# First stage of a 1-core decoder kernel: two weight pairs decoded before either adapter fold, pair 3 multiplied on its own, and nine unread TensorE products

**Trace summary.** How to read it: one execution, slowest core, us unless ns; L and a number is a source line. 1 busy time by engine, 2 the same in 40 slices (tenths; PEclk the granted TensorE clock), 3 DMA queues, 4 the chain that set the end, 5 groups by cost and what they waited for, 6 DMA issues and landing times.

```text
span 797.1 us, 10361 instructions
## 1 busy us (share of the span) xinstructions
PE 749.5 (94%) x3256; PEld 532.2 (67%) x3256; DVE 561.0 (70%) x1291; ACT 421.3 (53%) x759; POOL 242.4 (30%) x196
## 2 busy tenths in 40 slices
PE   3879999999999999999999999999999699999975
PEld 1335778787888888888888888888776334444433
DVE  5988776557798567637647665773246889999983
ACT  8793763564765345345426435441123367777651
POOL 0001121032354343343343333331112234444441
PEclk9999999999999999999999999999999989999997
DMA  7464220002323113202301310202052446666301
GB/s 201 160 232 151 61 72 1 1 14 79 106 75 112 39 41 80 92 14 83 103 14 46 110 57 14 80 13 74 1 132 66 100 126 159 162 170 172 94 27 41
DMA packets 31286, 67.27 MB, mean 84 GB/s; under 512 B 4800, under 2 KB 5184, under 8 KB 31232
## 3 DMA queue, kind: packets, MB, share of 16 engines
q1 hardware_dynamic: 31232, 66.60, 28.3%
HBM read 45.61 MB, written 4.19 MB: 62 GB/s over the span
## 4 chain that ended last, share of the span: by engine, by line
PE 67%; issue 13%; POOL 8%; DVE 8%; ACT 3%; DMA 1%; SPq 0%; POOLq 0%; DVEq 0%; ACTq 0%
PE ps L674 20%; PE ps L676 19%; PE ps L675 19%; POOL pn L1127 4%; PE ps L645 3%; POOL en L1076 2%; POOL pw L857 1%; DMA lb<-in_lora_attn_b 1%; PE ps L464 1%; PE ps L463 1%; PE ps L700 1%; PE ps L905 1%; DVE stats L535 1%; DVE piece_d L394 1%; DVE piece_c L390 1%
## 5 line engine op out<-in xcount | busy, mean ns | idle before, releaser
L674 PE MATMUL ps<-x_hi,w_hi 128*128 128x512 f32 x448 | 176.3, 393 | 0.2 <-POOL w_lo L525 0.2
L676 PE MATMUL ps<-x_hi,w_lo 128*128 128x512 f32 x448 | 174.7, 390 | 0.0
L675 PE MATMUL ps<-x_lo,w_hi 128*128 128x512 f32 x448 | 174.3, 389 | 0.0
L790 POOL TENSOR_TENSOR h_lo<-hf,h_hi 128x512 fp32r<-128x512 f32 x56 | 74.0, 1321 | 247.1 <-ACT h_hi L785 247.1
L799 DVE TENSOR_TENSOR acc<-acc,ps 128x512 f32<-128x512 f32 x112 | 76.4, 685 | 74.1 <-PE ps L676 74.1
L674 PEld LDWEIGHTS ps<-x_hi,w_hi 128*128 128x128 f32 x448 | 84.1, 188 | 21.7 <-issue 4.1
L778 DVE TENSOR_TENSOR hf<-hf,ps 128x512 f32<-128x512 f32 x56 | 38.4, 686 | 84.1 <-PE ps L676 84.1
L525 POOL TENSOR_TENSOR w_lo<-wt,w_hi 128x512 fp32r<-128x512 f32 x42 | 62.4, 1486 | 113.8 <-ACT w_hi L518 113.8
L676 PEld LDWEIGHTS ps<-x_hi,w_lo 128*128 128x128 f32 x448 | 84.1, 188 | 17.9
L675 PEld LDWEIGHTS ps<-x_lo,w_hi 128*128 128x128 f32 x448 | 84.2, 188 | 17.2
L772 ACT ACTIVATE hf<-ps 128x512 f32<-128x512 f32 x56 | 33.5, 598 | 107.5 <-PE ps L676 107.5
(11 more groups left out here) (153 smaller groups left out, 1320.2 us busy)
## 6 DMA issues: line engine op xcount, KB each, us to landing
codes_sb<-in_codes SPq DMA_DIRECT2D x40, 256.0 KB, 3.0
scale_sb<-in_scale_rows SPq DMA_DIRECT2D x80, 128.0 KB, 2.9
kc<-ku SPq DMA_DIRECT2D x64, 128.0 KB, 3.5
kx<-ku SPq DMA_DIRECT2D x32, 256.0 KB, 3.8
lft<-in_lora_ft SPq DMA_DIRECT2D x14, 512.0 KB, 4.4
acc<-in_x SPq DMA_DIRECT2D x4, 1024.0 KB, 8.7
ctx<-in_ctx SPq DMA_DIRECT2D x16, 256.0 KB, 5.3
out<-fin SPq DMA_DIRECT2D x16, 256.0 KB, 4.5
```

Of the source, the lines that this page charges most:

```text
L674: nc.tensor.matmul(bank, hi, rhs_hi, start=start, stop=False)
L675: nc.tensor.matmul(bank, hi, rhs_lo, start=False, stop=False)
L676: return nc.tensor.matmul(bank, lo, rhs_hi, start=False, stop=stop)
L790: nc.gpsimd.tensor_tensor(h_lo[:, c % 2, i], hf[:, i], h_hi[:, c % 2, i].bitcast(F32), ALU.subtract).then_inc(hlo_done, 1)
```

**Old kernel.**

| what | value |
|---|---|
| median of 3 runs | 798.52 us (797.0 to 798.75) |
| profiled execution, its own time | 799.29 us |
| its span | 797.1 us |
| TensorE (PE) busy over the span | 749.5 us, 94% |
| VectorE (DVE) busy over the span | 561.0 us, 70% |
| ScalarE (ACT) busy over the span | 421.3 us, 53% |

**Task.**

```
def _lin_lora(x, W, A, B):
    base = jnp.einsum('bsh,oh->bso', x, W)
    lora = jnp.einsum('bsr,or->bso', jnp.einsum('bsh,rh->bsr', x, A), B)
    return base + lora
q = _lin_lora(x, _dequant(codes_attn[0], scales_attn[0]), lora_A_h[0], lora_B_attn[0])
k = _lin_lora(x, _dequant(codes_attn[1], scales_attn[1]), lora_A_h[1], lora_B_attn[1])
v = _lin_lora(x, _dequant(codes_attn[2], scales_attn[2]), lora_A_h[2], lora_B_attn[2])
attn = (q + k + v) / 3.0
o = _lin_lora(attn, _dequant(codes_attn[3], scales_attn[3]), lora_A_h[3], lora_B_attn[3])
x1 = x + o
...
```

**Patch.** VectorE decodes pairs 0 and 1 and folds both afterwards; the two adapter products get PSUM banks of their own (6 and 7, 4 and 5), so the second no longer waits for the first fold. Pair 3 is multiplied on TensorE instead of being added to pair 4 on VectorE; the 48-row adapter product moves from behind pair 2 to behind pair 5. GpSimd fills a stretch of x_lo with ones, and TensorE multiplies it by itself nine times (4, 1 and 4 times, full 128 x 128 x 512 products in f32) into bank 0, before, between and behind the two 16-row products. Nothing reads these products: the first product of pair 2 overwrites bank 0.

```diff
--- before.py
+++ after.py
@@ -217,7 +217,7 @@
     CORR, MISC, QW, GATHER, ROUTE, KW = 0, 1, 2, 4, 5, 6
 
 
-    started = sem("started")
+    started, ones_set = sem("started"), sem("ones_set")
     eye_in_s, lora_in, nat_in = sem("eye_in"), sem("lora_in"), sem("nat_in")
     x_in = [sem(f"x_in{k}") for k in range(NCH)]
     pair_in = [sem(f"pair_in{k}") for k in range(2)]
@@ -411,10 +411,10 @@
             s, y, w = s.to_broadcast([P, 2 * D // QB, QB]), grid(y), grid(w)
         if 2 <= p < 4:
             dve.wait_ge(att_folded, p - 1)
-        elif p in (4, 6, 7):
-            dve.wait_ge(summed_in, p // 2 - 1 + p % 2)
-        elif p in (5, 8):
-            dve.wait_ge(kv_summed, p // 3)
+        elif 4 <= p < 8:
+            dve.wait_ge(summed_in, p - 3)
+        elif p == 8:
+            dve.wait_ge(kv_summed, 1)
         dve.wait_ge(mixed, MIX * p + 3)
         nc.vector.scalar_tensor_tensor(out=w, in0=y, scalar=SHIFT, in1=s, op0=ALU.add,
                                        op1=ALU.mult).then_inc(mixed, 1)
@@ -466,14 +466,23 @@
             mm = nc.tensor.matmul(bank, dn_r[:, f * P:(f + 1) * P], ldown_r[:], start=True, stop=True)
         mm.then_inc(lora_ready, 1)
 
+    def pe_warm(pe, n):
+
+        ones = x_lo[:, 0, 0:CH].bitcast(F32)
+        pe.wait_ge(ones_set, 1)
+        for _ in range(n):
+            nc.tensor.matmul(ps[:, 0], ones[:, 0:P], ones, start=True, stop=True)
+
+    def fold_bank(p):
+
+        return 6 - 2 * p
+
     def pe_attn_lora(pe, p):
 
         if p == 0:
             pe.wait_ge(lattn_in, 48)
-        else:
-            pe.wait_ge(att_folded, p)
         for i in (2 * p, 2 * p + 1):
-            mm = nc.tensor.matmul(ps[:, 6 + i % 2], lo4[0:R, 0, i * P:(i + 1) * P], lo4[0:R, 1],
+            mm = nc.tensor.matmul(ps[:, fold_bank(p) + i % 2], lo4[0:R, 0, i * P:(i + 1) * P], lo4[0:R, 1],
                                   start=True, stop=True)
         mm.then_inc(al_ready, 1)
 
@@ -481,8 +490,8 @@
 
         dve.wait_ge(mixed, MIX * p + MIX)
         dve.wait_ge(al_ready, p + 1)
-        nc.vector.tensor_tensor(w3[:, 2 * p:2 * p + 2], pair_of(p)[:], ps[:, 6:8],
-                                ALU.add).then_inc(att_folded, 1)
+        nc.vector.tensor_tensor(w3[:, 2 * p:2 * p + 2], pair_of(p)[:],
+                                ps[:, fold_bank(p):fold_bank(p) + 2], ALU.add).then_inc(att_folded, 1)
 
 
     def pe_t(pe):
@@ -634,8 +643,8 @@
     def pe_mt(pe, p):
 
         first, last = p == 2, p == PAIRS - 2
-        if p in (4, 7):
-            pe.wait_ge(kv_summed, p // 3)
+        if p == 7:
+            pe.wait_ge(kv_summed, 1)
         else:
             pe.wait_ge(mixed, MIX * p + MIX)
         if first:
@@ -1306,6 +1315,7 @@
 
         @block.gpsimd
         def _(pool):
+            nc.gpsimd.memset(x_lo[:, 0, 0:CH].bitcast(F32), 1.0).then_inc(ones_set, 1)
             nc.gpsimd.memset(half[:], -0.5).then_inc(started, 1)
             nc.gpsimd.memset(lft_low[:].bitcast(F32), 0.0).then_inc(started, 1)
             pool.wait_ge(started, 1)
@@ -1527,9 +1537,9 @@
 
             for p in range(PAIRS):
                 dve_pair(dve, p)
-                if p < 2:
-                    dve_attn_fold(dve, p)
                 if p == 1:
+                    dve_attn_fold(dve, 0)
+                    dve_attn_fold(dve, 1)
                     dve.wait_ge(eye_in_s, 16)
                     nc.vector.tensor_scalar(eye3[:], eye[:], 3.0, None, ALU.mult).then_inc(eye3_made, 1)
                 if p == 2:
@@ -1733,16 +1743,20 @@
 
         @block.tensor
         def _(pe):
+            pe_warm(pe, 4)
             pe_attn_lora(pe, 0)
+            pe_warm(pe, 1)
             pe_attn_lora(pe, 1)
+            pe_warm(pe, 4)
             pe_t(pe)
             pe_mt(pe, 2)
             pe_mt_eye(pe)
-            pe_mt_adapters(pe)
+            pe_mt(pe, 3)
             x_turn(pe, 0)
             x_turn(pe, 1)
             pe_mt(pe, 4)
             pe_mt(pe, 5)
+            pe_mt_adapters(pe)
             x_turn(pe, 2)
             x_turn(pe, 3)
             pe_mt(pe, 7)
```

**Estimate beforehand.** VectorE bounds the first stage until 42.16 us, TensorE after the change. Unread products ending at 23.9 us, then 44.6 us of work, end the stage near 68.5 instead of 70.7: 796.2 us, 8 in 10 between 794.0 and 798.4.

**Effect.** Run time stayed within half a per cent, up by 0.32%.

| what | before | changed |
|---|---|---|
| median, 6 runs each | 799.34 us (797.0 to 800.56) | 801.65 us (800.69 to 802.29) |
| profiled execution, its own time | 799.29 us | 801.62 us |
| its span | 797.1 us | 799.6 us |
| TensorE busy | 749.5 us | 765.3 us |
| first product of the next stage (L452) starts | 70.64 us | 70.64 us |

The changed kernel is slower: ratio 1.0032, 95% interval 1.0016 to 1.0048. The first stage, the only part that was meant to move, ends at the same hundredth of a microsecond, and the loss of 2.5 us in the profile lies in the last stage.

The account below looks back on a forecast made before the run.

Parts of the forecast that it names:

- only the first 70.7 us could change: First stage: only its 70.7 us can change; behind it TensorE is nearly always busy.
- The shift of the bound: First stage: VectorE bounds until 42.16 us; one more pair product, 6.9 us, makes TensorE the bound.
- the gain on VectorE: First stage: VectorE loses waits of 2.00 and 1.22 us, so pair 4 is ready near 39 instead of 42.16 us.
- The two slow starts of pair products: First stage, TensorE at 42.16 and 61.98 us: slow starts of 1.6 to 1.8 us go.
- The sum from the end of the unread products: First stage, TensorE: adapter, pair and identity products, turns and VectorE's last work take 44.6 us to the stage's end.
- One term: Before the last pair: 4.8 us for VectorE's last join, sum and x_lo with the next turns, 3.7 of adapters beneath.
- The start of that sum: First stage, TensorE: the last four unread products start at about 18.8 us, take about 5.1 and end at 23.9.
- The second term: Before the last four unread products: slow 16-row products at 3.4 us, with 1.7 us for the unread one between.
- The earlier end is carried on: Behind the first stage: an earlier start there is carried to the kernel's end one for one.
- The way to the other side: First stage: slow unread products (25.6 us), low clock under the last pair (1.7 us); end 71.9, time 799.7 us; slower 0.08.

**Why the prediction was wrong.**

The forecast was 796.2 us, 2.3 below the median of the kernel before as it was then known (798.5), by a first stage that ends at 68.5 instead of 70.7 us; measured were 801.65 us against 799.34, slower by 0.32% (0.16 to 0.48%). Two steps failed: the unread products took the whole gain of the first stage, and the last stage, which was held not to change, became longer.

- **The main cause of the loss is not in the changed stage.** The forecast held that only the first 70.7 us could change. In the profile that stretch and the one behind it took the same time in both kernels (the next stage began at 70.64 us in both, the last at 642.94 and 643.00), and the last stage took 156.6 us instead of 154.1. Removing one addition made VectorE's instruction stream one shorter. Instructions 1215 and 1727 of the stream, counted from 0, start 0.35 us late when they are computing ones; before, they were semaphore instructions, behind which the same work lost 0 and about 0.2 us. The second delay pushes VectorE's four tiny operations of a tile later against GpSimd's product, and two of them took 1.15 and 1.19 us instead of 0.16, where before one took 1.14; a third took 1.27 us at 655.83 us. The kernel before with one VectorE instruction fewer, and nothing else of the change, had both delays, all three long operations and a last stage of 157.0 us. The changed kernel with one instruction more had neither delay, two long operations and 155.1 us. So the number of instructions accounts for about 1.5 of the 2.5 us, and the unread products do not make the last stage longer.
- **What that leaves open.** The rest, about 1.1 us, is the long operation at 655.8 us, which is a tie: the tiny operation started 2 ns behind GpSimd's in the trace of the kernel before and took 0.16 us, 7 ns behind in the changed kernel and took 1.27, and 18 to 23 ns behind in four others, 1.26 each. It stayed with one instruction more, and it is not shown what moves it. When GpSimd's product was made to wait for the tiny operations, the ratio of the changed kernel was 0.9995 (0.9976 to 1.0013): without the long operations no loss could be measured. One instruction fewer in the kernel before lengthened the last stage by 2.9 us in the profile but moved the median only to 1.0009 (0.9992 to 1.0026). The mechanism and its price in a trace are shown, its price over many executions is not. Part of the measured loss may also be the clock: all six executions of the changed kernel had a granted clock of 0.978 to 0.980, with one instruction more seven of twelve had 0.984 to 0.987 and took 795.06 to 797.81 us, and the changed kernel was not run again.
- **The shift of the bound was right, the gain on VectorE was not.** VectorE was to be freed and TensorE to become the bound, and TensorE had no idle time from 20.77 to 70.64 us. The two slow starts of pair products went: 7.03 us each instead of 8.56 and 8.73. But pair 4 was ready at 41.3 us instead of 42.1, and the forecast had 39: the wait of 2.00 us for the first 16-row product did not go, it was replaced by one of 1.40 us for the second, which stood behind an unread product, and by 1.19 us of waits for ScalarE's pieces.
- **The sum from the end of the unread products was right.** 44.6 us were forecast, and 44.5 measured (26.12 to 70.64). One term came out by another way: 4.8 us were put down for VectorE's last join and sum, and measured were 4.56 us in which TensorE itself was busy, with the adapters and the turns.
- **The start of that sum was mis-sized, and took the whole gain.** The unread products were to end at 23.9 us and ended at 26.12: the first 16-row product started 1.1 us later (its data came at 11.35 instead of 10.25 us), the two 16-row products with the unread one between took 9.4 us instead of 8.5, and the last four 5.35 instead of 5.1. The second term was misread: the sum has 3.4 us for a 16-row product, and the row of the kernel before had 3.78. Why the first moved is open: the data came at 9.42 to 10.29 us in three traces of the kernel before and its variants, and at 10.52 to 11.35 in five of the changed kernel and its variants. The forecast took these products as given and did not ask what they bring. In the first stage they brought nothing that the traces show: the clock rose just behind 24 us with them and just before 24 without any of them, while VectorE's second fold had been done at 22.2 us. Without all nine the stage ended at 67.32 us, 3.3 sooner, and the profiled span was 3.3 us shorter.
- **The earlier end is carried on, as forecast.** Without the unread products the stage ended 3.32 us sooner, the last stage began 3.59 us sooner and the span was 3.3 us shorter (796.3 instead of 799.6); nothing swallowed it behind.
- **The way to the other side was a different one.** The forecast feared a low clock under the last pair; that did not come in the changed kernel (7.03 us). It came when the last four unread products alone were left out: 7.97 us.

The long operations have two inputs in SBUF and stand beside a GpSimd product that reads SBUF. The Trainium skill, page "SBUF — State Buffer", section "Who interferes with whom", says that a VectorE instruction with two SBUF inputs contends with a GpSimd instruction that reads SBUF, and that the shared ports are an exclusive lock. The traces agree: the operation that started at 655.83 us in the changed kernel ended at 657.10, and the GpSimd half product beside it at 657.09; by how little the order is decided is told above. For the late instructions, the Trainium skill, page "Advanced Engine Details and Errata", section "ISA Cache", has lines of 256 instructions and two of them. The traces agree in part. Besides 1215 and 1727, number 703 was 0.35 us late in both kernels and number 447 was 0.37 us late in the changed one, in a stretch where TensorE is nearly always busy. All four lie whole multiples of 256 apart, but 959 and 1471, which fit the same spacing, were not late. That a line is being loaded is an inference, not shown.

**What to carry to other kernels.**

A product that only keeps TensorE busy has to be judged by when it lets the useful product behind it start: look up in the records when the clock rose without it, and compare. Such a product also has to reach up to the useful one: the first four here ended at 7.9 us, the data came at 11.35, and the clock was low again. In a stage where small VectorE operations run beside GpSimd, look for ties of some 20 ns and set the order by a wait; otherwise an instruction more or fewer hundreds of microseconds earlier can move the stage by 1.5 us or more, as here. When a change moves the time and its own stage does not, subtract the start times of the same instructions in both traces and look where the difference jumps.

**What the runs showed of the hardware.**

- Two 16-row products of 3.78 us each, with a full-depth one between them, left the clock at 1.2 GHz (granted 0.50 from 12 to 24 us). So did two in a row without an unread product, 7.19 us together: the weight loads behind them still took 0.20 us at 23.42, and 0.12 from 24.04 on.
- The start of a VectorE instruction can hang on its number in the stream: numbers 1215 and 1727 started 0.40 us after the end of the one before (0.05 is usual) in five traces with 1852 instructions, and as semaphore instructions they cost 0 to 0.19 us in the three with 1853.
- A 128x1 VectorE operation of 0.16 us took 1.13 to 1.27 us when it came 7 to 153 ns behind the start of GpSimd's product, and ended 13 to 18 ns behind its end, in all 15 cases of the eight traces. In the one case of 2 ns it was not held up. Two in a row were each held up, once by each half of the product.
